# Output projection, LayerNorm and FFN of a decoder layer in one block, batch by batch, with rows transposed in fp32

**Profiler page.** The page is one execution under the profiler, slowest core; times in us unless marked ns, Lnnn a source line. Parts: engine busy times, 40 slices in busy tenths (PEclk is TensorE's granted clock), DMA queues, the critical chain, the costliest instruction groups (busy, mean ns, idle before and its releaser), DMA issues. The chain is left out here.

```text
span 1074.6 us, 17019 instructions
## 1 busy us (share of the span) xinstructions
PE 921.0 (86%) x5602; PEld 678.6 (63%) x5614; DVE 742.5 (69%) x1646; ACT 571.4 (53%) x1156; POOL 283.5 (26%) x190
## 2 busy tenths in 40 slices
PE   6987886898998999899984599999999996429958
PEld 5865764786887888788773256666666664214434
DVE  3421762786768677776856778888888885976765
ACT  3346331564446455454622377888888784137751
POOL 0112000000000000000000057898889850306700
PEclk9998898998999999999997779999999999659979
DMA  5899522002001100100005698867877511900001
GB/s 181 276 356 369 165 65 98 20 2 69 21 1 43 35 10 0 59 29 0 10 1 113 225 261 214 206 159 212 219 192 171 144 39 33 213 37 3 0 10 69
DMA packets 94356, 116.35 MB, mean 108 GB/s; under 512 B 32673, under 2 KB 61985, under 8 KB 94177
## 3 DMA queue, kind: packets, MB, share of 16 engines
q1 hardware_dynamic: 85360, 83.98, 28.9%
q0 software_dynamic: 8944, 31.73, 8.9%
HBM read 83.18 MB, written 26.21 MB: 102 GB/s over the span
## 5 line engine op out<-in xcount | busy, mean ns | idle before, releaser
L1440 DVE CUSTOM_DVE_ANT_0 xprobs<-xscore,mask_half 128x1024 f32<-128x1024 f32 x128 | 155.2, 1215 | 9.6 <-PE xscore L1339 5.6
L1398 ACT ACTIVATE xprobs<-xprobs,xneg_max 128x1024 f32<-128x1024 f32 x128 | 146.2, 1143 | 4.9 <-DVE xneg_max L1440 4.7
L1304 POOL DMA_DIRECT2D ffn_weight_rows<-in_wg x8 | 5.8, 726 | 514.5 <-POOLq L1041 514.4
L1352 PE MATMUL xtrans<-identity,xprobs 128*128 128x128 f32 x1024 | 135.8, 276 | 3.8 <-ACT xprobs L1398 2.0
L1352 PEld LDWEIGHTS xtrans<-identity,xprobs 128*128 128x128 f32 x1024 | 118.7, 141 | 26.5 <-ACT xprobs L1398 8.7
L808 ACT ACTIVATE probsT_hi<-trans_bank 128x128 fp32r<-128x128 f32 (+3 forms) x128 | 55.3, 432 | 135.4 <-PE trans_bank L726 76.3
L1451 DVE COPY xprobsT<-xtrans 128x512 f32<-128x512 f32 x128 | 88.5, 691 | 45.0 <-issue 22.2
L1339 PE MATMUL xscore<-packed_k,packed_q 128*128 128x512 f32 x256 | 98.2, 468 | 11.9 <-PEq L1041 8.9
L1409 ACT ACTIVATE xprobsT<-xtrans 128x512 f32<-128x512 f32 x128 | 76.4, 597 | 58.3 <-PE xtrans L1352 56.9
L798 ACT ACTIVATE probs<-probs,neg_max 128x512 f32<-128x512 f32 (+3 forms) x128 | 71.8, 561 | 44.0 <-DVE neg_max L895 41.2
L1310 POOL TENSOR_SCALAR ffn_weight_rows<-ffn_weight_rows 128x1024 f32<-128x1024 f32 x24 | 87.4, 3643 | 2.2
(11 more groups left out here) (217 smaller groups left out, 2153.4 us busy)
## 6 DMA issues: line engine op xcount, KB each, us to landing
packed_k<-keys_split SPq DMA_DIRECT2D x32, 512.0 KB, 13.4
packed_q<-queries_split SPq DMA_DIRECT2D x32, 256.0 KB, 5.7
keys_split<-key_hi SPq DMA_DIRECT2D x16, 256.0 KB, 4.8
keys_split<-key_lo SPq DMA_DIRECT2D x16, 256.0 KB, 5.8
ctx_rows<-in_wg POOLq DMA_DIRECT2D x8, 512.0 KB, 8.6
ctx_rows<-in_wu POOLq DMA_DIRECT2D x8, 512.0 KB, 7.2
values_scratch<-value_out SPq DMA_DIRECT2D x16, 256.0 KB, 2.3
ctx_rows<-in_wd POOLq DMA_DIRECT2D x8, 512.0 KB, 7.5
```

The lines of the kernel that those rows point to most:

```text
L1352: last = nc.tensor.transpose(p_t[hp][:, h2, t * P:t * P + P], S[u % 2][:, (2 * hp + h2) * HT + t, lb * P:lb * P + P], k.ident[:, :])
L1398: nc.scalar.activation(sl, sl, ACT.Exp, bias=nmax[:, u % 2, i:i + 1], scale=-1.0, accum_out=den[:, u % 2, i:i + 1]).then_inc(s["exp"], 1)
L1440: nc.vector.tensor_tensor_reduce(S[u % 2][:, i, :], p_s[i % 2][:, :], mask[UNITS[u][1]][:, i % HT, :], -1.0, BIG, ALU.add, ALU.min, nmax[: ...
```

**Starting point.**

| what | value |
|---|---|
| time, median of 3 runs | 1075.2 us (1073.59 to 1076.21) |
| time of the profiled execution | 1076.53 us |
| its span | 1074.6 us |
| busy: PE, DVE, ACT, POOL | 921.0, 742.5, 571.4, 283.5 us |
| mean granted TensorE clock | 0.932 |
| last step of the cross attention (DVE, the scaled copy) | 906.23 us, takes 0.42 |
| first weight transpose by DMA issued | 907.66 us |
| PE busy in 910 to 915, 935 to 940, 940 to 950 us | 0.00, 0.16, 0.00 us |
| PE busy in 970 to 1020 us | 9.95 us in each 10 |
| PE busy in 1020 to 1030 us | 0.91 us |
| ACT work in the gate and up stage, mean of one: SiLU; square; its read-out | 687; 623; 191 ns |

**Reference program.**

```python
def _dyn_quant(x):                       # cross attention, EPS = 1e-8
    s = jnp.maximum(jnp.max(jnp.abs(x), axis=-1, keepdims=True) / 127.0, EPS)
    return jnp.clip(jnp.round(x / s), -127.0, 127.0), s
def _w8a8_linear(x, w, b):
    qx, sx = _dyn_quant(x)
    qw, sw = _quant_weight(w)
    return jnp.einsum('bnc,oc->bno', qx, qw) * (sx * sw[:, 0]) + b
...
def activation_quant(x):                 # FFN, EPS = 1e-5
    s = 127 / jnp.clip(jnp.max(jnp.abs(x), axis=-1, keepdims=True), EPS, None)
    return jnp.clip(jnp.round(x * s), -128, 127) / s
h = jax.nn.silu(bit_linear(x, w_gate)) * bit_linear(x, w_up)
h = rms_norm(h, ln_weight)               # ln_weight * h * rsqrt(mean(h*h) + 1e-6)
return bit_linear(h, w_down)
...
x = x + _L0_attn_ref(_layernorm(x), ...)
x = x + _L0_xattn_ref(_layernorm(x), ...)    # o, then _w8a8_linear(o, wo, bo)
x = x + _L0_ffn_ref(_layernorm(x), ...)
```

**Modification.** The three blocks become one, `tail_block`. It takes the two batches one after the other: steps 0 to 15 of the gate and up products belong to batch 0, steps 16 to 31 to batch 1, and the row steps of batch 1 (normalise, round, transpose) stand between the products of batch 0. Rounding, RMS scales, rounding of tiles 0 to 2 and transposes of tiles 0 and 1 of the hidden rows of batch 0 stand between the products of batch 1. The output rows of batch 0 get their scales at the end of the cross attention block, on VectorE, and are rounded there on GpSimd, which also adds the output bias to x. Output rows and LayerNorm rows are transposed in fp32 with the rounding constant still in them; ScalarE takes the constant off as it copies them out of PSUM. The clips are gone. LayerNorm and RMS roots are a power on GpSimd and one Newton step on VectorE in place of ScalarE's square root. GpSimd rounds the LayerNorm rows and adds the projection to x. The hidden rows are rounded in place by ScalarE, and the transposed half tiles are copied out by ScalarE and VectorE. The down products write two banks of their own. Transposes and projection have two PSUM banks each, where there were three.

```diff
--- before.py
+++ after.py
@@ -1322,6 +1322,16 @@
                 pool.sem_inc(s_mask[half], GROUPS // B)
             for n in range(NPIECE):
                 ternary(n)
+            bias = wrow[:, 0, 0:E]
+            pool.dma_start(bias, io["xbo"].rearrange("(a n) -> a n", a=1).to_broadcast([P, E])).then_inc(s_row[0], 16)
+            pool.wait_ge(s_row[0], (NPIECE // 2 + 1) * 16)
+            for t in range(NT):
+                chain.step(nc.gpsimd.tensor_tensor(k.X[:, t, :], k.X[:, t, :], bias, ALU.add))
+            pool.wait_ge(k.s_rows, TB + 2)
+            for t in range(TB):
+                rows = out_rows(O, t)
+                chain.step(nc.gpsimd.tensor_scalar(rows, rows, k.soinv[:, t:t + 1], ROUND, ALU.mult, ALU.add))
+            chain.sync()
             pool.wait_ge(s_stored, NPIECE * 16)
...
+                if isinstance(g, int) and g == GROUPS - 1:
+                    row_scales(x)
+
+            rows_chain = Chain(dve, k.s_rows)
+
+            def row_scales(x):
+
+                first = PER + MAX
+                if first <= x < first + TB:
+                    t = x - first
+                    if t == 0:
+                        dve.wait_ge(s["out"], ONE + GROUPS // B * NU)
+                    rows_chain.step(nc.vector.tensor_reduce(k.so[:, t:t + 1], out_rows(O, t), AX.XYZ, ALU.max,
+                                                            apply_absolute_value=True))
+                elif x == first + TB:
+                    so, soinv = k.so[:, 0:TB], k.soinv[:, 0:TB]
+                    rows_chain.sync()
+                    rows_chain.link(nc.vector.tensor_scalar(so, so, 1.0 / 127.0, 1e-8, ALU.mult, ALU.max))
+                    rows_chain.link(nc.vector.reciprocal(soinv, so))
+
             dve.sem_inc(s["out"], ONE)
             pipe.slots(dve, slot)
...
-def cross_output_block(k, O, ff):
...
-def ffn_rows_block(k, ff):
...
+def out_rows(O, t):
+
+    b, tb = divmod(t, TB)
+    return O[:, 2 * b:2 * b + 2, :, tb, :]
+
+
+def newton_step(nc, chain, total, out, tmp):
+
+
+    chain.link(nc.vector.tensor_tensor(tmp, out, out, ALU.mult))
+    chain.link(nc.vector.tensor_tensor(tmp, tmp, total, ALU.mult))
+    chain.link(nc.vector.tensor_scalar(tmp, tmp, -0.5, 1.5, ALU.mult, ALU.add))
+    chain.link(nc.vector.tensor_tensor(out, out, tmp, ALU.mult))
+
+
+def tail_block(k, O, ff, out):
...
+    y = H[:, 3, :, :]
+    oT = H[:, 2, 0:4, :].rearrange("p t c -> p (t c)").bitcast(BF16).rearrange("p (q r) -> p q r", q=KC)
+    t1 = H[:, 2, 4:8, :]
...
+        HID_ROUND = {20: 0, 23: 1, 26: 2}
+        HID_INT = {22: 0, 25: 1, 28: 2}
+        HID_TR = {25: 0, 28: 1}
...
+            def transpose_out(t):
+                if t >= TB:
+                    pe.wait_ge(s["o_int"], t - TB + 1)
+                if t >= 2:
+                    pe.wait_ge(s["ev"], t - 1)
+                rows = out_rows(O, t)
+                for q in range(KC):
+                    last = nc.tensor.transpose(p_t[t % 2][:, q * P:q * P + P], rows[:, q // 2, q % 2, :], k.ident[:, :])
+                last.then_inc(s["tr"], 1)
+
+            def project_out(t):
+                pe.wait_ge(s["ev"], t + 1)
+                if t == 0:
+                    pe.wait_ge(k.s_out_in, 16)
+                if t >= 2:
+                    pe.wait_ge(s["o_t1"], t - 1)
+                for q in range(KC):
+                    last = nc.tensor.matmul(p_o[t % 2][:, :], oT[:, q, t * P:t * P + P], k.woT[:, q, :], start=q == 0,
+                                            stop=q == KC - 1)
+                last.then_inc(s["o_mm"], 1)
+            def transpose_rows(t):
+                pe.wait_ge(s["y_int"], t + 1)
+                pe.wait_ge(s["ev"], NT + t - 1)
+                for q in range(KC):
+                    last = nc.tensor.transpose(p_t[t % 2][:, q * P:q * P + P], y[:, t, q * P:q * P + P], k.ident[:, :])
+                last.then_inc(s["tr"], 1)
...
+            def transpose_hidden(t):
+                pe.wait_ge(s["h_int"], t + 1)
+                for hf, read in enumerate(("h_eva", "h_evv")):
+                    if t == 0:
+                        pe.wait_ge(s["ev"], 2 * NT - 1 + hf)
+                    else:
+                        pe.wait_ge(s[read], t)
+                    b16 = p_t[hf][:, :].bitcast(BF16)
                     for n in range(8):
+                        last = nc.tensor.transpose(b16[:, n * P:n * P + P],
                                                    hq[:, t % 2, (8 * hf + n) * P:(8 * hf + n + 1) * P], k.ident16[:, :])
+                    last.then_inc(s["h_tr"], 1)
 
             def down(t):
+                pe.wait_ge(s["h_eva"], t + 1)
+                pe.wait_ge(s["h_evv"], t + 1)
+                if t == 0:
+                    pe.wait_ge(ff.s_down, KC * 16)
+                    pe.wait_ge(s["o_t1"], NT)
+                elif t >= 2:
+                    pe.wait_ge(s["done"], t - 1)
                 for n in range(FC):
+                    last = nc.tensor.matmul(p_o[t % 2][:, :], hT[:, t % 2, n, :], wdT[:, n, :], start=n == 0,
                                             stop=n == FC - 1)
                 last.then_inc(s["down"], 1)
 
+            transpose_out(0)
+            for t in range(NT):
+                if t + 1 < NT:
+                    transpose_out(t + 1)
+                project_out(t)
+            for t in range(TB):
+                transpose_rows(t)
+            for i in range(STEPS):
+                product(i)
+                if 7 <= i < 7 + TB:
+                    transpose_rows(TB + i - 7)
+                if i in HID_TR:
+                    transpose_hidden(HID_TR[i])
+            for t in range(NT):
+                down(t)
+                if t + 2 < NT:
+                    transpose_hidden(t + 2)
 
         @block.scalar
         def _(act):
+            def evacuate_out(t):
+                act.wait_ge(s["tr"], t + 1)
+                nc.scalar.activation(oT[:, :, t * P:t * P + P], p_t[t % 2][:, :].rearrange("p (q c) -> p q c", q=KC),
+                                     ACT.Identity, bias=minus_round[:, 0:1]).then_inc(s["ev"], 1)
+
+            def round_out(t):
+                act.wait_ge(s["o_inv"], 1)
+                rows = out_rows(O, t)
+                round_product(nc, rows, soinv[:, t:t + 1], rows, k).then_inc(s["o_int"], 1)
+
+            def normalise(t):
+                act.wait_ge(s["rstd"], t // TB + 1)
+                nc.scalar.activation(y[:, t, :], X[:, t, :], ACT.Identity, bias=nbias[:, t:t + 1],
+                                     scale=rstd[:, t:t + 1]).then_inc(s["y_there"], 1)
+
+            def evacuate_rows(t):
+                act.wait_ge(s["tr"], NT + t + 1)
+                nc.scalar.activation(yT[:, :, t * P:t * P + P], p_t[t % 2][:, :].rearrange("p (q c) -> p q c", q=KC),
+                                     ACT.Identity, bias=minus_round[:, 0:1]).then_inc(s["ev"], 1)
+
...
+            def round_hidden(t):
+                act.wait_ge(s["h_inv"], t // TB + 1)
+                round_product(nc, H[:, :, t, :], inv[:, t:t + 1], H[:, :, t, :], k).then_inc(s["round"], 1)
+
+            def evacuate_hidden(t):
+                act.wait_ge(s["h_tr"], 2 * t + 1)
+                if t >= 2:
+                    act.wait_ge(s["down"], t - 1)
+                nc.scalar.activation(hT[:, t % 2, 0:8, :].rearrange("p n c -> p (n c)"), p_t[0][:, :].bitcast(BF16),
+                                     ACT.Copy).then_inc(s["h_eva"], 1)
+
+            act.wait_ge(s["psteps"], 1)
+            for t in range(TB):
+                evacuate_out(t)
+            round_out(TB)
+            for t in range(TB, NT):
+                if t + 1 < NT:
+                    round_out(t + 1)
+                evacuate_out(t)
+            for t in range(TB):
+                normalise(t)
+            for t in range(TB):
+                evacuate_rows(t)
+            for i in range(STEPS):
+                silu(i)
                 if i:
                     square(i - 1)
+                if i < TB:
+                    normalise(TB + i)
+                if 7 <= i < 7 + TB:
+                    evacuate_rows(TB + i - 7)
+                if i in HID_ROUND:
+                    round_hidden(HID_ROUND[i])
+                if i in HID_TR:
+                    evacuate_hidden(HID_TR[i])
+            square(STEPS - 1)
+            for t in range(2, NT):
+                if t + 1 < NT:
+                    round_hidden(t + 1)
+                evacuate_hidden(t)
 
         @block.gpsimd
         def _(pool):
+            chain = Chain(pool, s["psteps"])
+
+            def add_out(t):
+                pool.wait_ge(s["o_t1"], t + 1)
+                nc.gpsimd.tensor_tensor(X[:, t, :], X[:, t, :], t1[:, t % 4, :], ALU.add).then_inc(s["x_add"], 1)
+
+            def root(b):
+                tiles = slice(b * TB, b * TB + TB)
+                pool.wait_ge(s["var"], b + 1)
```

(212 more changed lines are left out.)

177 lines of the change are left out of this document (35 added, 142 removed).

**Predicted.** It took no engine as the limit for long in the relays, ScalarE as the gate and up stage's limit and TensorE as the down stage's. 1075 - 23 (relay) + 8 (stage) - 13 (tail) = 1047 us, range 1038 to 1057.

**Outcome.** Run time went down by 2.6%.

The kernel takes 1045.99 us (median of 4 runs, 1045.2 to 1048.61), against 1074.64 us for the kernel before on the same chip (four runs, the three of the table above among them). The ratio is 0.9736, with a 95% interval of 0.9715 to 0.9758: faster, by 28.7 us. The span of the profiled execution is 1045.9 us against 1074.6.

What follows compares the result with a forecast made beforehand.

Steps and rivals of the forecast that it cites:

- -23 us in the relay: Between cross attention and first gate product: gate products start near 941 us instead of 964.01, 23 us saved.
- No engine is the limit for long: From the cross attention's end at 906.65 us to the first gate product at 964.01: short steps, TensorE mostly idle.
- Rounding on GpSimd at 1.8 us a tile, 7.3 us for four: First relay: rounding is half of 3.64 us per 512-wide row tile; four take 7.3 us, to about 939.
- the maxima of batch 0: First relay: LayerNorm scales of batch 0 come near 926 us, its maxima near 932.
- The stage gets 8 us longer and ScalarE becomes its limit: Gate and up products: ScalarE gets about 14 us more work and becomes the limit, about 64 us where 56 were.
- The price of an fp32 transpose: First relay: four fp32 transposes per tile at 277 ns, plus about 0.9 us of products; eight tiles end near 926.
- The tail 13 us shorter: After the stage: tile 3 transposes start some 12.7 us in, then 25 us to the end; 38 us against 51.
- The strongest way to be slower: GpSimd's new steps cost several times the rows' rates, delaying relays and gate stage 30 us or more: 1080 us; slower 0.02.

**Why the prediction came close, and which steps of it failed.**

The kernel after the cross attention has three stretches: the relay (the row steps up to the first gate product), the stage (the gate and up products) and the tail (the rest). The prediction forecast 1047 us (1038 to 1057), faster with a chance of 0.96, from -23 us in the relay, +8 in the stage and -13 in the tail. Measured were 1046 us, from -31.3, +12.5 and -11.3. That the total came so close is luck: the relay got 8.3 us more out of the change than forecast, the stage and the tail 6.2 us less, and the cross attention ended 1.4 us later.

**The main cause.** VectorE was the limit of the relay between cross attention and gate products, busy for 51.6 of 57.4 us, and the change takes 31.7 us of that away: the relay fell to 26.1 us. Of the 51.6 us, 6.6 were waiting for GpSimd, which the profile counts as busy. Most of the gain comes from the cheaper row steps and the smaller part from the batch order. With the batch order undone and the cheaper steps kept, the kernel took 1051.84 us (ratio 0.9758 to the kernel before, against 0.9736 for the full change). From the end of the cross attention on it was 24.5 us shorter than the kernel before, of 30.1; VectorE was busy for 28.1 us less in the relay, and the relay was 21.7 us shorter.

Parts of the change, each measured alone, moved the relay as follows: 9.6 us for the batch order; 8.7 for the passes that take the constant off and the clips (put back, the kernel took 1051.14 us); 5.3 for the scales and the rounding of batch 0 inside the cross attention (put back into the tail block, 1047.52 us, as the stage got 3.9 us shorter); 4.3 for the bias added there (done alone in the kernel before, 1071.36 us against 1076.25). The first three were taken out of the changed kernel and the last was put into the kernel before, and one profile can differ from the next by 1.7 us, so their sum of 27.9 beside the relay's 31.3 is a rough account and no division of it. The additions and normalisations moved off VectorE, 9.2 us of its work in the relay before, the square root and two block joins were not separated.

**"No engine is the limit for long" in the relay: failed.** The prediction read the relay as a row of hand-overs, since TensorE was idle. VectorE was 90% busy. The forecast names no sum of VectorE's work in the relay, neither before nor after, though the work that leaves VectorE was the main cause.

**Rounding on GpSimd at 1.8 us a tile, 7.3 us for four: mis-sized, from the wrong row.** It measured 0.70 us a tile and 2.7 for four. The row taken, line 1310 with 3.64 us for 1024 columns, adds a constant and takes a minimum. The multiply and add of the change is line 1309 one step earlier. In the timeline of the kernel before:

```profile
849.07 1.13 POOL L1309 TENSOR_SCALAR ffn_weight_rows<-ffn_weight_rows,ffn_weight_scale 128x1024 f32<-128x1024 f32 x1
850.29 3.64 POOL L1310 TENSOR_SCALAR ffn_weight_rows<-ffn_weight_rows 128x1024 f32<-128x1024 f32 x1
```

Half of 1.13 us is 0.57. The 4.6 us between 7.3 and 2.7 are over half of the 8.3 us by which the relay was underestimated. The other part lay ahead of it: the maxima of batch 0 ended 20.8 us after the cross attention, forecast 25.4.

**The stage gets 8 us longer and ScalarE becomes its limit: the size fell short, the cause failed.** It got 12.5 us longer. ScalarE's added work was sized well, 13.1 us against 14, but it was busy for 54.4 of 68.5 us and was not the limit. The added transposes are 3.5 us (four times 0.44 and twice 0.89), not 6. TensorE's waits are 7.0 us, 6.4 of them for VectorE's hidden product and 0.6 for ScalarE, and 1.8 us more are products at half clock behind the first wait. With the squares of ScalarE cut to 8 of 512 columns the stage lost only 3.3 us, though ScalarE lost 11.4 us of work, and the three waits for VectorE stayed. VectorE runs a maximum of 2.3 us, scale chains and roundings between two hidden products, while TensorE has two banks to run ahead. One wait came from GpSimd's late backlog: with the RMS weights loaded before the weight transposes the stage was 3.6 us shorter and the kernel took 1041.7 us.

**The price of an fp32 transpose: mis-sized.** The 277 ns are the mean duration of one, and they overlap. Four of them occupy TensorE for 0.44 us in a row, not 1.1. TensorE was through with all eight tiles of output rows 12.6 us after the cross attention, where the forecast had 19.

**The tail 13 us shorter: held, but for 1.7 us.** The transposes of tile 3 came 12.05 us after the stage, forecast 12.7. Then TensorE ran at half clock at first (granted 0.50 from 1014.7 to 1020 us): the transposes took 1.89 us in place of 0.89 and the first 16 down products 5.25 in place of 3.45. From those transposes to the end of the products it took 28.0 us, forecast 25. The forecast's 38 and 51 us leave out the last addition and the store, 3.2 us in both kernels.

**The strongest way to be slower**, GpSimd's steps several times dearer than the rows, did not come. Its power of four columns takes 1.03 us and its additions 1.27 us a tile. The Trainium skill, "GPSIMD Engine Reference", section "4.1 Engine selection", advises VectorE for elementwise work and gives GpSimd about twice its time with two inputs. The trace agrees, with 1.27 us for GpSimd's addition and 0.68 for VectorE's in the kernel before. Moving them took 5.4 us off VectorE where VectorE was the limit; what that alone was worth, no run here shows.

**What to carry to other kernels.**

Where TensorE is idle, add up the busy time of each other engine in that stretch before calling it a chain of hand-overs: an engine at 90% is the limit, and most of the work taken off it comes back, here 21.7 us of relay for 28.1 us of VectorE's time, until another limit takes over. Price a moved instruction by a row with the same two operations and operands, and see what ran beside it, since a busy time can hold waits for another engine. Steps put between products are not free for an engine that frees TensorE's banks. Here that order cost 13.3 us in one stage to win 18.9 around it.

**What the runs showed of the hardware.**

- VectorE's passes from SBUF to SBUF that scale or add (`tensor_scalar`) wait for GpSimd's instructions, and the profile counts the wait as VectorE's busy time: eight passes beside GpSimd's additions took 1.25 us each in the kernel before and 0.43 without them; scale steps of four columns took up to 1.30 us beside GpSimd and 0.23 without. GpSimd's additions took 1.37 us each there and 1.25 moved into the cross attention. A row maximum, also from SBUF, was not held: 0.69 us at 943.48 us beside GpSimd's weighting.
- VectorE's clips out of PSUM were not held: with the passes put back, the clip at 911.68 us took 0.41 us while GpSimd added from 910.93 to 914.83 us, and the pass beside the same additions, at 912.90 us, took 0.80.
- On GpSimd, add with minimum over 128x1024 fp32 took 3.64 us and multiply with add 1.13.
- TensorE stood still for 4.1 us ahead of 1014.72 us. The granted clock was 0.50 from 1015 to 1020 us, and 16 down products took 5.25 us in place of 3.45.
